# A selective-scan layer with a gated feed-forward stage: norms on ScalarE, B split by GpSimd, a two-slot ring of placed B, and y summed by TensorE in half tiles

### What is the reference?

```python
xn = layernorm(_layernorm(x))                     # two norms in a row: /sqrt(var+1e-5), then alpha*(x-mean)/(std+1e-6)+bias
x_in, z = split(xn @ in_proj_w.T + in_proj_b)
x_conv = silu(causal_conv4(x_in) + conv_b)
Bm, Cm = split(x_conv @ x_proj_w.T + x_proj_b)
dt = clip(softplus(x_conv @ dt_proj_w.T + dt_proj_b), 1e-4, 10)
for t in range(2048):                             # state h: (2, 512, 16)
    h = exp(clip(dt_t * A, -10, 0)) * h + dt_t * B_t * xc_t
    if t % 16 == 15: h = h * min(1, 10 / |h|)     # norm over the 16 states
    y_t = sum_n C_t[n] * h[:, n] + D * xc_t
out = (y * silu(z)) @ out_proj_w.T + out_proj_b
x2 = x + layernorm(_layernorm(x) + out)
xf = _layernorm(x2); xp = xf shifted by one token
r = sigmoid((mu_r*xf + (1-mu_r)*xp) @ W_r.T)
k = square(relu((mu_k*xf + (1-mu_k)*xp) @ W_k.T))
return x2 + r * (k @ W_v.T)
```

### What does the change do?

In the scan stage both norms of the input leave VectorE. The second norm's statistics are no longer measured: both deviations follow from one variance (`deviations`, on ScalarE), VectorE makes factors of two elements per row (`factors`), and ScalarE applies both norms. The four small operations that split B into high and low parts go to GpSimd (`split_b`). The placed B matrix `bd` has two slots in a ring in place of four, and GpSimd places one group every four slots. `gather_y` works on half tiles, 64 tokens of each batch at a time (128 columns instead of 256): the first half's groups 0 to 2 run in chunks 6 and 7 of the tile itself, its group 3 in chunk 0 of the next tile, and the second half's four groups in chunks 1 and 2. The last two dt projections and what follows them move from chunk 2 to chunk 3, and the split of the decays over the slots (`PART`) changes. In the second stage the two norms are applied by ScalarE, the three element-wise steps after them go from GpSimd to VectorE, GpSimd keeps two additions that need no result of the unit, and the order of the units' work on TensorE, ScalarE and VectorE changes.

```diff
-    PART = (0, 5, 10, 16, 22, 27, 29, 32, 42, 48, 54, 60, 64)
+    PART = (0, 6, 12, 18, 25, 31, 37, 43, 49, 52, 55, 60, 64)
-        bd = sb("bd", [P, GR, B, N, CH], F32R)
+        bd = sb("bd", [P, 2, B, N, CH], F32R)
@@ GpSimd, scan stage
-                need(pool, s_dbx, SLOTS * (tile - 1) + 4 * k + 4)
+                need(pool, s_dbx, SLOTS * tile + 4 * (k - 2) + 4)
+            def split_b(f2):
+                pool.wait_ge(s_bc, 2 * (f2 + 1))
+                pl.tensor_tensor(b_tok[:, :, :], raw, bias, ALU.add).then_inc(s_bsplit, 1)
+                need(pool, s_stack[3], 128 * f2)
+                for hi in hi_lo:
+                    pl.tensor_tensor(hi, raw, bias, ALU.add).then_inc(s_bsplit, 1)
+                pool.wait_ge(s_bsplit, 3 * (f2 + 1))
+                pl.tensor_tensor(b_lo[:, :].rearrange("p (b n) -> p b n", b=B), b_tok[:, :, :], hi_lo[0], ALU.subtract).then_inc(s_ul, 1)
+                    if s == 10 and inside(i, 1):
+                        split_b(i + 1)
-                    if s == 2 and inside(i, 0):
-                        place_b(i, 3)
-                    if s in (13, 14, 15) and inside(i, 1):
-                        place_b(i + 1, s - 13)
+                    if s in (1, 5, 9) and inside(i, 0):
+                        place_b(i, 1 + s // 4)
+                    if s == 13 and inside(i, 1):
+                        place_b(i + 1, 0)
@@ ScalarE, scan stage
+                def deviations(f1):
+                    act.wait_ge(s_var, 2 * f1 + 2)
+                    sc.activation(lnv[:, 0, :], mv[:, :, 1], ACT.Ln, bias=eps).then_inc(s_ln, 1)
+                    sc.activation(lnv[:, 1, :], mv[:, :, 1], ACT.Ln, bias=tiny, scale=D / (D - 1.0)).then_inc(s_ln, 1)
+                    act.wait_ge(s_ln, 2 * f1 + 2)
+                    sc.activation(rstd[:, 0, :], lnv[:, 0, :], ACT.Exp, scale=-0.5).then_inc(s_std, 1)
+                    sc.activation(rstd[:, 1, :], lnv[:, 1, :], ACT.Exp, scale=0.5).then_inc(s_std, 1)
+                def norm1(f1):
+                    act.wait_ge(s_rec, 4 * f1 + 1)
+                    for b in range(B):
+                        sc.activation(xt[:, b, :], xt[:, b, :], ACT.Identity, bias=rstd[:, 3, b:b + 1], scale=rstd[:, 0, b:b + 1]).then_inc(s_xn1, 1)
+                def norm2():
+                    act.wait_ge(s_rec, 4 * f1 + 4)
+                    act.wait_ge(s_xn1, 2 * (f1 + 1))
+                    need(act, s_xconv, f1)
+                    for b in range(B):
+                        sc.activation(xn2[:, b, :], xt[:, b, :], ACT.Copy, scale=rstd[:, 2, b:b + 1]).then_inc(s_xn2, 1)
...
@@ TensorE, scan stage
+                def gather_y(tile, q, half, e, end=EG - 1):
                     if half == 0 and e == 0:
+                        pe.wait_ge(s_p, SLOTS * tile + SLOTS // 2)
+                        need(pe, s_y, 2 * tile)
                     if half == 1 and e == 0:
+                        pe.wait_ge(s_p, SLOTS * (tile + 1))
+                        pe.wait_ge(s_y, 2 * tile + 1)
                     for n in range(N):
                         m = e * N + n
                         ins = te.matmul(p_y[:, e * 128:(e + 1) * 128], ident[:, :],
+                                        decay[q][:, :, 4 * half:4 * half + 4, m * CH:(m + 1) * CH], start=(n == 0), stop=(n == N - 1))
+                    if half == 1 or e == end:
                         ins.then_inc(s_y_ps, 1)
                 for c in range(NCH):
                     if inside(i, 0):
                         make_dbx(i, par, B * c + 1)
+                    if c == 0:
                         if old:
+                            gather_y(i - 1, 1 - par, 0, 3)
+                        if now:
+                            dt_proj(0)
+                            dt_proj(1)
+                    if c == 1 and old:
+                        gather_y(i - 1, 1 - par, 1, 0)
+                        gather_y(i - 1, 1 - par, 1, 1)
                     if c == 2:
                         if old:
+                            gather_y(i - 1, 1 - par, 1, 2)
+                            gather_y(i - 1, 1 - par, 1, 3)
                         if soon:
                             turn_xn()
+                    if c == 3 and now:
+                        dt_proj(2)
+                        dt_proj(3)
+                        bc_proj()
+                    if c == 4 and soon:
+                        in_proj(0)
+                        in_proj(1)
+                    if c == 5 and now:
+                        turn_u()
...
+                    elif inside(i, 0):
+                        if c == 6:
+                            gather_y(i, par, 0, 0)
+                        if c == 7:
+                            gather_y(i, par, 0, 1)
+                            gather_y(i, par, 0, 2)
@@ VectorE, scan stage: norm1, norm2_stats, norm2 and split_b are gone; new:
+                def factors(f1):
                     dve.wait_ge(s_std, 2 * f1 + 2)
+                    v.scalar_tensor_tensor(out=rstd[:, 3, :], in0=mv[:, :, 0], scalar=-1.0, in1=rstd[:, 0, :],
+                                           op0=ALU.mult, op1=ALU.mult).then_inc(s_rec, 1)
+                    v.tensor_tensor(rstd[:, 1, :], rstd[:, 1, :], rstd[:, 0, :], ALU.mult).then_inc(s_rec, 1)
+                    dve.wait_ge(s_rec, 4 * f1 + 2)
                     v.tensor_scalar(rstd[:, 1, :], rstd[:, 1, :], STD_EPS, None, ALU.add).then_inc(s_rec, 1)
+                    dve.wait_ge(s_rec, 4 * f1 + 3)
                     v.reciprocal(rstd[:, 2, :], rstd[:, 1, :]).then_inc(s_rec, 1)
...
@@ second stage, GpSimd: make_x2 and make_out are gone
+            def add_beta(u):
                 pool.wait_ge(s_ld_x[u % 4], 16 * (u // 4 + 1))
+                pl.tensor_tensor(xr0[u % 4], xr0[u % 4], bb, ALU.add).then_inc(s_xb, 1)
                 if has(j + 2):
+                    need(pool, s_mv2, 2 * (j + 1))
                     add_out_b(j + 2)
+                if has(j + 2):
+                    need(pool, s_mix, 4 * (j + 1))
+                    add_beta(j + 2)
@@ second stage, ScalarE
+            def norm2(u):
+                act.wait_ge(s_r2, 2 * (u + 1))
+                need(act, s_f_ps, u - 1)
+                for b in range(B):
+                    sc.activation(xf[u % 2][:, b, :], xr0[u % 4][:, b, :], ACT.Identity, bias=std[u % 2][:, 6, b:b + 1],
+                                  scale=std[u % 2][:, 4, b:b + 1]).then_inc(s_xf, 1)
+            def norm1(u):
+                act.wait_ge(s_r1, 2 * (u + 1))
+                need(act, s_x2, 2 * (u - 1))
+                for b in range(B):
+                    sc.activation(nrm[u % 2][:, b, :], xn1[u % 3][:, b, :], ACT.Identity, bias=std[u % 2][:, 5, b:b + 1],
+                                  scale=std[u % 2][:, 2, b:b + 1]).then_inc(s_nrm, 1)
+                if has(j):
+                    norm2(j)
+                if has(j + 1):
+                    norm1(j + 1)
+                if has(j):
+                    move_xf(j)
...
@@ second stage, TensorE: the order is now turn_xf(j), z_proj(j+3), k_proj(j), out_proj(j+2), r_proj(j), v_proj(j)
@@ second stage, VectorE
+            def make_x2(u):
+                n = nrm[u % 2][:, :, :]
+                dve.wait_ge(s_nrm, 2 * (u + 1))
+                v.tensor_tensor(n, n, ab, ALU.mult).then_inc(s_x2, 1)
+                dve.wait_ge(s_x2, 2 * u + 1)
+                dve.wait_ge(s_xb, u + 1)
+                v.tensor_tensor(xr0[u % 4], xr0[u % 4], n, ALU.add).then_inc(s_x2, 1)
+            def add_x2(u):
+                r = res[u % 2][:, :, :]
+                dve.wait_ge(s_rv, u + 1)
+                v.tensor_tensor(r, r, xr0[u % 4], ALU.add).then_inc(s_out, 1)
```

More of the change, by code:

```diff
@@ L207, in fill_stack @@
                 if k == 0:
-                    sp.wait_ge(s_ul, B * (tile + 1))
+                    sp.wait_ge(s_ul, (B + 1) * (tile + 1))
                 need(sp, s_dbx, SLOTS * (tile - 1) + 4 * k + 4)
@@ L413, in move_bc, with move_y @@
                         need(act, s_c_st[b], 16 * f2)
-                    need(act, s_bsplit, 4 * f2)
+                    need(act, s_bsplit, 3 * f2)
                     sc.activation(c_sb[:, :], p_c[0:N, 0:B * T], ACT.Identity, bias=c_bias[:, 0:1]).then_inc(s_bc, 1)
                     sc.activation(b_raw[:, :], p_c[:, B * T:B * T + B * N], ACT.Copy).then_inc(s_bc, 1)
[L418 to L422, removed]
+                def move_y(tile, half, groups):
+                    act.wait_ge(s_y_ps, 5 * tile + (EG * half if groups == EG else 2) + 1)
+                    if half == 0:
+                        need(act, s_yo_st, 16 * tile)
+                    sc.activation(yo[:, 0:groups, :].rearrange("p e (b c t) -> p e b c t", b=B, c=NCH)[:, :, :, 4 * half:4 * half + 4, :].rearrange("p e b c t -> p e b (c t)"),
+                                  p_y[:, 0:groups * 128].rearrange("p (e b n) -> p e b n", e=groups, b=B), ACT.Copy).then_inc(s_y, 1)
                 def split_u(b):
@@ L427, in split_u, with decays @@
```

(95 more changed lines are left out.)

160 lines of the change are left out of this document (27 added, 133 removed).

### What does the profiler show before the change?

One profiled execution on the slowest core, in us unless ns is written; L12 is line 12 of the kernel. 1 busy time (PEld: TensorE's weight loads), 2 busy tenths in 40 slices (PEclk: granted clock), 3 DMA queues, 4 the chain that ended last, 5 costly groups with the idle time before them and its releaser, 6 DMA issues. The chain is left out here.

```text
span 1606.4 us, 19967 instructions
## 1 busy us (share of the span) xinstructions
PE 1199.7 (75%) x5440; PEld 984.0 (61%) x5440; DVE 1403.3 (87%) x2268; ACT 914.9 (57%) x2324; POOL 779.3 (49%) x411
## 2 busy tenths in 40 slices
PE   2463959595959595959595959595959596888886
PEld 1342748484847484748474847484847485777775
DVE  3589999999989898899899988999999866999995
ACT  2866565656565656565656565656555412566653
POOL 0045546464545454546464545454555551455553
PEclk8775878787978797979697979796979798999997
DMA  2233131314141313131314131314140334344410
GB/s 88 43 84 67 60 80 60 80 60 93 48 94 47 93 46 94 47 88 51 94 47 93 46 94 47 92 47 93 40 100 21 93 117 171 125 155 158 139 59 27
DMA packets 80245, 127.71 MB, mean 79 GB/s; under 512 B 22160, under 2 KB 44304, under 8 KB 80144
## 3 DMA queue, kind: packets, MB, share of 16 engines
q1 hardware_dynamic: 80144, 126.67, 29.3%
HBM read 71.04 MB, written 29.62 MB: 63 GB/s over the span
## 5 line engine op out<-in xcount | busy, mean ns | idle before, releaser
L313 POOL TENSOR_TENSOR sb_decay<-sb_decay,sb_c_ring 128x1024 f32<-128x1024 f32 x254 | 594.1, 2355 | 589.5 <-DVE sb_inj L904 589.5
L917 DVE TENSOR_TENSOR_SCAN sb_decay<-sb_decay,dbx 128x1024 f32<-128x1024 f32 x256 | 571.5, 2274 | 13.7
L604 PE MATMUL p_y<-sb_decay,sb_ident 128*128 128x256 f32 x1920 | 463.8, 401 | 10.5 <-ACT sb_yo L422 10.5
L440 ACT ACTIVATE sb_decay<-sb_dt,sb_a_neg 128x256 f32<-128x256 f32 x1024 | 426.7, 495 | 0.0
L604 PEld LDWEIGHTS p_y<-sb_decay,sb_ident 128*128 128x128 f32 x1920 | 381.6, 201 | 73.2 <-ACT sb_yo L422 13.5
L540 PE MATMUL dbx<-sb_bd,sb_stack 48*128 48x256 f32 x1024 | 193.8, 326 | 240.1 <-DVE sb_decay L917 229.0
L540 PEld LDWEIGHTS dbx<-sb_bd,sb_stack 48*128 48x128 f32 x1024 | 150.7, 210 | 288.2 <-DVE sb_decay L917 255.3
L449 ACT ACTIVATE sb_sq<-sb_decay 128x64 f32<-128x64 f32 x256 | 78.6, 307 | 395.0 <-DVE sb_decay L917 393.5
L809 DVE TENSOR_SCALAR sb_decay<-sb_decay 128x1280 f32<-128x1280 f32 (+1 forms) x192 | 175.5, 914 | 27.6 <-ACT sb_decay L440 19.9
L553 PE MATMUL p_a<-sb_xconv,sb_w_dt 128*128 128x256 f32 x256 | 93.9, 530 | 72.8 <-DVE sb_xconv L754 72.8
L553 PEld LDWEIGHTS p_a<-sb_xconv,sb_w_dt 128*128 128x128 f32 x256 | 64.5, 264 | 91.1 <-DVE sb_xconv L754 39.0
(11 more groups left out here) (123 smaller groups left out, 1655.7 us busy)
## 6 DMA issues: line engine op xcount, KB each, us to landing
sb_c_ring<-c_d SPq DMA_DIRECT2D x128, 256.0 KB, 4.1
sb_stack<-sb_stage_hi SPq DMA_DIRECT2D x128, 66.0 KB, 2.5
sb_stack<-sb_stage_lo SPq DMA_DIRECT2D x128, 66.0 KB, 2.4
xc_d<-sb_xconv SPq DMA_DIRECT2D x16, 512.0 KB, 2.6
sb_stack<-sb_stage_hi SPq DMA_DIRECT2D x128, 64.0 KB, 2.3
y_d<-sb_yo SPq DMA_DIRECT2D x16, 512.0 KB, 3.0
sb_decay<-xc_d SPq DMA_DIRECT2D x16, 512.0 KB, 3.6
sb_decay<-y_d SPq DMA_DIRECT2D x16, 512.0 KB, 5.1
```

The lines of the kernel that those rows point to most:

```text
L313: pl.tensor_tensor(h, h, cc, ALU.mult).then_inc(s_p, 1)
L440: ins = sc.activation(decay[1 - par][:, :, :, m * CH:(m + 1) * CH], dt[:, e, :].rearrange("p (b c t) -> p b c t", b=B, t=CH), ACT.Exp, sca ...
L604: ins = te.matmul(p_y[:, 0:B * T], ident[:, :], decay[1 - par][:, :, :, m * CH:(m + 1) * CH], start=(n == 0), stop=(n == N - 1))
L917: v.tensor_tensor_scan(hh, hh, dbx[:, b, :], 0.0, ALU.mult, ALU.add).then_inc(s_scan, 1)
```

### How fast was the old version?

| what | before |
|---|---|
| time, median of 3 runs (lowest to highest) | 1606.7 us (1604.78 to 1608.71) |
| time of the profiled execution | 1608.31 us |
| its span | 1606.4 us |
| mean granted clock of TensorE, share of full speed | 0.838 |
| scan stage, 500 to 580 us: busy PE / DVE / ACT / POOL | 62.90 / 72.50 / 48.21 / 41.18 us of 80 |
| second stage, 1420 to 1460 us: busy PE / DVE / ACT / POOL | 36.07 / 39.40 / 24.33 / 20.09 us of 40 |
| two scans of chunk 1 of neighbouring tiles begin at | 506.12 and 586.37 us |

### What was expected?

The prediction took VectorE to set the scan stage's pace, busy 72.5 of 80 us. 35 us saved there, 6 lost to waits for dbx and 6 gained in the second stage made 35, hence about 1571 us, range 1540 to 1598.

### Faster or slower?

The kernel now needs 1.7% more time.

The changed kernel takes 1634.36 us (1633.15 to 1634.42, four runs) against 1606.92 us before (four runs; the three of the table above gave 1606.7): a ratio of 1.017, 95% interval 1.0152 to 1.0187. It is 27.4 us slower, and the prediction had 1571 us.

A forecast was written before the change was run, and what follows sets the result against it.

The forecast's parts named there:

- 35 us from VectorE's norms: Scan stage: second statistics and both normalisations leave VectorE, about 2.2 us of a tile of 80, 35 us over 16 tiles.
- 6 lost on TensorE: Scan stage, early chunks: VectorE waits 1.2 us more per tile for dbx, 0.8 returns later; net 0.4, 6 us in all.
- 6 gained in the second stage: Second stage: moving GpSimd's steps frees 27 us of VectorE, norms 26, three steps return 34; only 6 us counted.
- The prediction's strongest objection: TensorE pacing chunks 0 to 2 costs 32 us, longer norms in the second stage 16: about 1620 us; slower given 0.09.
- the small operations cancel: Scan stage, VectorE: operations on two or 32 elements that leave and arrive were taken to cancel, so counted as nothing.

### Why was the prediction wrong?

The prediction was 1571 us: 35 us from VectorE's norms, 6 lost on TensorE, 6 gained in the second stage. The kernel took 1634.4 us against 1606.9.

**The main cause: TensorE waits for a copy that ScalarE does late.** Both halves of y are summed in the one PSUM tile `p_y`. The second half starts in chunk 1, but ScalarE copies the first half out only after the squares, the scale and two softplus of chunk 0, 8.0 us after TensorE had finished it (575.02 - 567.03). TensorE waits 2.7 us, its granted clock falls from 1.00 to 0.50, the 64 products of 128 columns behind the wait take 10.2 us in place of 7.4, and `make_dbx`, TensorE's products that VectorE's next chunk needs, stands behind them: VectorE waits 5.5 us for it in every tile of the loop. With that copy alone moved to the head of chunk 0, the kernel took 1573.95 us, 60.4 us less. Most loop tiles fell from 81.9 to 78.0 us: 2.7 of wait and 1.2 of slow products, which took 9.04 us where they had taken 10.23. The late copy costs more than the whole loss.

**The step that failed** was the term for TensorE: "some 1.2 us more per tile" of VectorE waiting for `dbx`, 0.4 net of what the later chunks would give back. The net was 5.7 us per tile (6.5 after, 0.8 before). The term was sized from the products' durations, which hold at full clock (7.41 us for 64). What it left out is that a half can't begin before the half ahead of it has left its only PSUM tile, where that copy stands in ScalarE's list, and that TensorE runs slower behind such a wait. The code showed the first two: two halves, one `p_y`, the copy (`move_y`) after `softplus(1)`, and the second sum waiting on `s_y`.

**The loss on the other side was named, with another cause.** The prediction's strongest objection was that TensorE's load in chunks 0 to 2 holds VectorE up by 2 us more per tile, which with 16 us lost in the second stage would make 1620 us. That load is real but small: with the copy early, 0.9 to 1.1 us of wait before chunk 3 stay. The 1.5 us that most loop tiles still wait before chunk 2 go with the slow clock: in three of the ten loop tiles of that same kernel the clock stayed at 1.00, the 64 products took 7.4 us instead of 9.0, VectorE did not wait before chunk 2, and the tile took 76.3 us instead of 77.9. With the copy early and unused products added to keep TensorE busy, loop tiles that were not held up otherwise took the same 76.3 us.

**VectorE's 35 us were 23.** With the norms and the split of B alone the kernel took 1583.7 us. VectorE's busy time fell by 31.4 us in that kernel (1403.3 to 1371.9), so most of the work did leave it; but 1.0 us more per tile was waited for softplus, right where the second normalisation had stood: what was taken out there had covered a wait. It was wrong to count an operation's duration as gained without looking at the wait behind it. That the small operations cancel was wrong as well, to the good: two new ones on the factors take 0.3 us per tile (1.5 + 1.5 in ten tiles), and the four of the split that left had taken 0.7 (8.7 in twelve). VectorE's clips of the decays rose from 918 to 964 ns, twelve per tile, for a reason that stays open.

**The second stage's 6 us were none.** With the old second stage put back the changed kernel took 1635.1 us. One part of the mechanism was right: without GpSimd's steps beside it, VectorE's first mix of xf with its shift fell from 1372 to 482 ns. But ScalarE does the norm of the next unit ahead of the move of xf out of PSUM, and VectorE waits 1.7 us per unit there (25.8 us in 15); TensorE was busy for 36.6 of 40 us. A unit took 14.29 us before and 14.18 after (residual to residual, 1461.16 to 1475.45 and 1459.92 to 1474.10). Which of the two, that wait or TensorE's own work, now holds the stage was not tried.

Taken one after the other, the steps measured are -23 us for the norms and the split of B, -10 for all the rest of the change with the copy early (1583.7 to 1574.0), and +60 for the late copy, together +27. The rest of the change, half tiles of y with the reordering, the smaller ring and the new second stage, is therefore no loss as a whole; the place of the copy in ScalarE's list is. Half tiles by themselves were not run. How a loop tile's loss divides between wait and clock can be read from tile 3, which nothing else disturbs: 81.9 us in the changed kernel, 79.1 with the copy still late but TensorE kept busy by unused products, 76.3 with the copy early and TensorE kept busy, so about 2.8 us each. The totals of the kernels with unused products don't show this, since every second tile of their loop lost several us to idle time of TensorE's issue. The loop tiles that alternate by 1.6 us are the clock too, in the kernel with the copy early (products of y, 9.0 or 7.4 us) and in the one with the norms and the split alone (there read in one pair of tiles: input projections at a clock of 0.55 or 1.00); why the same instructions meet either clock, and what makes the tiles of the kernel before differ, stays open.

### What carries over to other kernels?

Where a change cuts an accumulation into pieces in one PSUM tile, follow the copy between the pieces: who makes it, what stands ahead of it in that engine's list, and what the product engine has queued behind the wait. A wait of TensorE can cost more than its length: here 2.7 us of waiting were followed by products that took 2.8 us longer at half clock, and an in-order list hands the sum to whoever needs the results behind it. Before counting an operation's time as saved, look whether it covers a wait that will then show.

### What did the runs show of the hardware?

- TensorE's granted clock was 1.00 up to 570.5 us, and 0.50 from 575.65 on, after 5 us in which it was busy for 1.45; in the same place, kept busy by unused products, it ran 64 products in 7.41 us in place of 10.23.
- The same wait did not always bring the clock down: with the copy early TensorE was busy for 1.4 of 2.5 us at that place in each of two neighbouring tiles (548.3 to 550.8 and 626.3 to 628.8 us), and the next 2.7 us were granted 0.68 in the first and 1.00 in the second.
- A loop can outgrow what TensorE holds of its code. The changed kernel moved 33 packets on the instruction queue (0.54 MB), the ones with added products 69 and 70 (1.13 and 1.15 MB), and every second loop tile, from the second pass on, then took 2 to 7 us more than its neighbours, with up to 5.9 us of idle time that only TensorE's own issue ended. One added product per tile was enough to set this off. The changed kernel with the old second stage has the changed kernel's scan loop, and there it happened once: 42 packets, nine more, and one gap of 4.2 us that only TensorE's issue ended. The Trainium skill, "Runtime: NRT & Kernel Launch", section "Instruction fetch mechanics", says that a taken branch whose target is not held stops an engine until the code has been fetched; the packets and the place, once per pass of the loop, agree. That the changed kernel's loop ran its five passes without such a gap shows that TensorE can keep a loop's code from pass to pass. Which size is the limit was not measured.
- On VectorE a mix of two SBUF operands took 1372 ns beside GpSimd's element-wise steps and 482 ns without them, and 1372 again with the old second stage put back into the changed kernel. The Trainium skill, "SBUF — State Buffer", section "SBUF: two separate sides", says that VectorE and GpSimd share a pair of ports which one instruction holds to its end, among others where the VectorE one has two inputs in SBUF and the GpSimd one reads SBUF; the trace agrees, with these numbers.
